# Graph attention with an expert feed-forward on one core: edge counting in smaller groups, edges and weights turned on TensorE

## The chip, the cores and the metric

One NeuronCore of a Trainium2 chip runs the whole program; nothing is shared with other cores. The metric is the device time of one execution in microseconds (us), lower is better. The time of the kernel before is the median of three runs.

## The reference, cut to what matters

A graph has 1250 nodes with 768 features each, and 40000 edges (`src`, `dst`), sorted by `dst`. Two graph attention layers are followed by a soft mixture of 64 experts with 16 slots each.

```python
def gat_layer(x, W, a_src, a_dst, bias, src, dst, heads, out_c, concat):
    h = (x @ W).reshape(n, heads, out_c)
    al_s = einsum('nhc,hc->nh', h, a_src)
    al_d = einsum('nhc,hc->nh', h, a_dst)
    e = leaky_relu(al_s[src] + al_d[dst], 0.2)
    m = segment_max(e, dst);  ex = exp(e - m[dst]);  z = segment_sum(ex, dst)
    alpha = ex / (z[dst] + 1e-16)
    out = segment_sum(h[src] * alpha[:, :, None], dst)
    return out + bias
x = x + gnn(layernorm(x), src, dst)     # 8 heads x 96, elu, then 1 head x 768
x = x + ffn(layernorm(x))               # dispatch softmax, 64 experts 768 -> 1536 -> 768, combine softmax
```

## The kernel before, in words

All tensors are float32 and live in one SBUF tensor `arena` of 53,200 words per partition (the built program puts it at byte 16,512 of a partition); names such as `CNT3`, `KEY`, `RG` are views of it at fixed word offsets. PSUM is one tensor `ps` of 8 banks. Each engine has its own instruction stream, written out by hand and tied together by semaphores; there is no scheduler. Nodes are kept as 10 tiles (`NT`) of 125 (`NP`).

**Start.** SP issues, in this order, the edges (L355, 40 groups x 8 per partition, so runs of 32 bytes), the two vectors `a` of the first layer spread over 128 partitions (L357), W1 in six pieces (L359) and x in two (L361). POOL makes the identity matrix, clears the counts (L484), takes the maximum over partitions of each group's smallest and largest destination (`partition_all_reduce`, L493) and then multiplies W1 by the `a` vectors (L501, 12 products of 128x768). DVE sums each product over a head's columns (L852), so that W1 has 8 more columns on each side and one product x.W1 gives `h`, `al_s` and `al_d`. Between these sums DVE takes mean and variance of the ten tiles of x (`stats`, L847 and L848), ACT takes the root, DVE normalises (L868) and works out the keys of the edges (L875 to L907).

**Counting.** The attention is dense: `CNT3[s, k, d]` counts the edges from node 125k+s to node d. The 40000 edges are 320 chunks of 125, one edge per partition. For each chunk two 0/1 matrices are built on DVE, `OB` (source modulo 125) and `OK` (500 columns: source tile 0 to 9 times 50 destinations), and PE multiplies them (L1325), which adds up counts in PSUM. A group is 8 chunks; its destinations lie in a window of `WIN` = 50 from the group's smallest one. After a group DVE adds the PSUM result into `CNT3` at an offset that it reads from memory (`window`, L920, and `added`, L927). If a group did not fit the window the whole would be repeated for all windows (`nwin` > 1); the destinations of 1000 neighbouring edges of this input differ by at most 33, so this does not happen. `count_pair` does 8 groups; it runs in a register loop four times (L943) and once written out. In the loop, offsets and semaphore values are registers. PE's loop (from L1307) mixes the groups with turning a normalised tile (`flip`, L1307) and multiplying it by W1 (`features`, L1316, 240 matmuls of 392 columns).

**Attention.** `NEGS` marks the pairs without an edge (L966). For each of 16 blocks (8 heads x 2 halves of the destinations) DVE takes the maximum over sources (`running_max`, L983 to L990), its shift (`shifts`, L997 to L1000), which SP spreads over partitions through DRAM (`spread_rows`, L384, L390); ACT does relu and exp (L629, L638), POOL adds the shift (L527), DVE weighs with the counts (L1028) and PE gathers (L1380). Meanwhile W2 and its vectors, which SP fetches after the last tile of h (L366, L368), are multiplied on POOL (L513) and summed on ACT (`second_vectors`, L614). POOL clears `R2B` and `RZB` (L519) only after that, and SP's first `spread_rows` waits for it (`rows_zero`). The second layer and the softmaxes follow.

**Experts.** From the end of the second layer on SP streams the experts' weights, 604 MB in 384 DMAs of 1.5 MB (L460), into a ring `RG` of three slots; PE consumes them (L1622, L1654). A slot's row is 6,144 bytes per partition and expert.

## Time and profile before

| | us |
|---|---|
| median of three runs (lowest, highest) | 2508.22 (2506.24, 2515.97) |
| the profiled execution, its own time | 2502.64 |
| its span, first to last instruction | 2500.9 |
| PE busy, DVE busy, ACT busy, POOL busy | 1773.5, 831.1, 480.9, 348.3 |
| moved by DMA | 647.98 MB, mean 259 GB/s |

The profile shows one execution; all sums are made against its span, and 1.7 us of its time lie around the span. "Idle before" a group of instructions names what its engine waited for. Instructions of the sequencer (register operations, loads of registers) carry a q behind the engine's name (DVEq); they issue the others and run ahead of the engine where nothing stops them.

### The profile page before, as it was taken

What the parts mean: (1) busy time and instruction counts of PE and PEld (TensorE: products, weight loads), DVE (VectorE), ACT (ScalarE), POOL (GpSimd) and SP (SyncE); (2) the same over time, 40 slices, a digit from 0 to 9 for tenths busy, and PEclk for the clock granted to TensorE, in tenths of its full rate; (3) what the DMA queues carried; (4) which work ended last, traced back from release to release, by engine and by line L of the source; (5) the groups of instructions that cost most, each with busy time, mean ns of one, the idle gap of its engine ahead of it and who ended that gap; (6) DMA issues with size and microseconds to landing.
All of it is one profiled execution on the core that took longest, in us unless ns stands there. A gap on an engine that the chain in (4) does not pass through costs nothing.

```text
span 2500.9 us, 22864 instructions
## 1 busy us (share of the span) xinstructions
PE 1773.5 (71%) x8951; PEld 776.5 (31%) x8951; DVE 831.1 (33%) x1378; ACT 480.9 (19%) x687; POOL 348.3 (14%) x272
## 2 busy tenths in 40 slices
PE   0799377778999888767666676667676676665666
PEld 0455234345656444322122122122122122121222
DVE  4898899995323311210110110111111111100102
ACT  0011577887322021110010010010010010000000
POOL 4000677776240000000000000000000000000000
PEclk9999697889999999888888889888988888887878
DMA  5000111111050300399999999999999999999998
GB/s 117 1 0 20 62 53 56 56 55 47 31 125 1 151 0 0 147 416 416 417 416 416 417 411 417 417 412 417 417 404 417 416 416 417 416 410 417 417 413 312
DMA packets 133968, 647.98 MB, mean 259 GB/s; under 512 B 19142, under 2 KB 22214, under 8 KB 133873
## 3 DMA queue, kind: packets, MB, share of 16 engines
q1 hardware_dynamic: 133873, 646.65, 65.1%
q8 instruction: 67, 1.10, 0.2%
q14 instruction: 28, 0.23, 0.0%
HBM read 638.80 MB, written 3.98 MB: 257 GB/s over the span
## 4 chain that ended last, share of the span: by engine, by line
DMA 45%; PE 28%; DVE 6%; ACT 5%; issue 3%; SPq 1%; POOL 0%; DVEq 0%; ACTq 0%
DMA arena<-in_L_ffn_w_dram 44%; PE ps L1654 6%; PE ps L1467 5%; PE ps L1622 5%; PE ps L1517 4%; PE ps L1431 2%; ACT ps L638 1%; PE ps L1380 1%; DVE arena L1028 1%; DVE ps L987 1%; ACT arena L629 1%; SPq L460 1%; PE ps L1545 1%; PE ps L1582 1%; DMA arena<-row_dram 1%
## 5 line engine op out<-in xcount | busy, mean ns | idle before, releaser
L1622 PE MATMUL ps<-arena 128*32 128x512 f32 x2304 | 339.7, 734 | 253.7 <-DMA arena<-in_L_ffn_w_dram 251.6
L1654 PE MATMUL ps<-arena 128*32 128x384 f32 x3072 | 356.9, 621 | 199.7 <-DMA arena<-in_L_ffn_w_dram 199.7
L1259 DVE SCALAR_TENSOR_TENSOR arena<-ps,arena 125x384 f32<-125x384 f32 x160 | 98.8, 618 | 517.0 <-PE ps L1582 514.7
L1380 PE MATMUL ps<-arena 125*97 125x313 f32 x640 | 229.1, 504 | 52.6 <-DVE arena L1028 45.5
L1654 PEld LDWEIGHTS ps<-arena 128*32 128x32 f32 x3072 | 108.3, 133 | 432.5 <-DMA arena<-in_L_ffn_w_dram 250.8
L527 POOL TENSOR_TENSOR arena<-arena 125x626 f32<-125x626 f32 x160 | 221.8, 1409 | 45.7 <-ACT arena L629 37.6
L1622 PEld LDWEIGHTS ps<-arena 128*32 128x32 f32 x2304 | 76.6, 127 | 470.7 <-DMA arena<-in_L_ffn_w_dram 279.5
L569 POOL COPY arena<-arena 128x384 f32<-128x384 f32 x14 | 6.7, 508 | 1200.1 <-PE ps L1622 1069.9
L1204 DVE RECIPROCAL arena<-ps 128x1 f32<-128x1 f32 x8 | 1.3, 168 | 505.7 <-PE ps L1545 505.7
L1380 PEld LDWEIGHTS ps<-arena 125*97 125x97 f32 x640 | 113.1, 190 | 153.8 <-DVE arena L1028 65.6
L1028 DVE SCALAR_TENSOR_TENSOR arena<-ps,arena 125x626 f32<-125x626 f32 x160 | 127.9, 801 | 29.5 <-ACT ps L638 29.5
L638 ACT ACTIVATE ps<-arena 125x626 f32<-125x626 f32 x160 | 124.3, 777 | 53.6 <-DVE arena L1028 41.5
L1467 PE MATMUL ps<-arena 125*125 125x384 f32 (+1 forms) x400 | 130.4, 486 | 0.8 <-ACT arena L661 0.8
L1545 PE MATMUL ps<-arena 125*128 125x384 f32 (+1 forms) x320 | 126.9, 524 | 2.6 <-DVE arena L1186 2.6
L629 ACT ACTIVATE arena<-arena 125x626 f32<-125x626 f32 x160 | 128.3, 803 | 0.0
L1582 PE MATMUL ps<-arena 128*125 128x384 f32 x320 | 124.2, 515 | 1.1 <-issue 1.1
L780 ACT ACTIVATE arena<-arena 128x1 f32<-128x1 f32 x8 | 1.6, 203 | 577.6 <-DVE arena L1212 577.6
L1517 PE MATMUL ps<-arena 128*125 128x512 f32 x240 | 111.9, 625 | 0.0
L987 DVE SCALAR_TENSOR_TENSOR ps<-arena,ps 125x626 f32<-125x626 bf16 x128 | 111.0, 867 | 2.2
L1325 PE MATMUL ps<-arena 125*125 125x500 f16 x320 | 80.2, 400 | 23.1 <-DVE arena L916 23.1
L916 DVE TENSOR_SCALAR arena<-arena 125x500 f16<-125x500 f16 x320 | 86.8, 345 | 18.3 <-PE ps L1325 18.2
L1467 PEld LDWEIGHTS ps<-arena 125*125 125x125 f32 x400 | 74.3, 187 | 54.3 <-ACT arena L661 1.4
(205 smaller groups left out, 1535.2 us busy)
## 6 DMA issues: line engine op xcount, KB each, us to landing
arena<-in_L_ffn_w_dram SPq DMA_DIRECT2D x384, 1536.0 KB, 16.1
arena<-in_x_dram SPq DMA_DIRECT2D x2, 3360.0 KB
arena<-al_dram SPq DMA_DIRECT2D x16, 313.0 KB, 3.9
arena<-row_dram SPq DMA_DIRECT2D x16, 312.5 KB, 3.6
arena<-in_L_gnn_W_dram SPq DMA_DIRECT2D x12, 384.0 KB, 6.3
arena<-row_dram SPq DMA_DIRECT2D x16, 273.4 KB, 4.2
out_dram<-arena SPq DMA_DIRECT2D x5, 672.0 KB
arena<-in_L_ffn_phi_dram SPq DMA_DIRECT2D x1, 3072.0 KB, 29.2
```

The lines of the kernel that those rows point to most:

```text
L527: g.tensor_tensor(RL[u % 4], RL[u % 4], R2B[b % 3][0:NP, :], ALU.add).then_inc(summed, 1)
L629: a.activation(RL[u % 4], ADB[b % 2][0:NP, :], ACT.Relu, scale=1 - SLOPE, bias=ALSU[:, k, h:h + 1]).then_inc(upper_ready, 1)
L638: a.activation(XB[u % 2], two(RL[u % 4]), ACT.Exp, bias=ALSL[:, k, h:h + 1]).then_inc(e_ready, 1)
L987: v.scalar_tensor_tensor(out=MAXB, in0=edges, scalar=al, in1=MAXB, op0=ALU.add, op1=ALU.max).then_inc(max_step, 1)
L1028: v.scalar_tensor_tensor(out=two(PR[u % 3]), in0=XB[u % 2], scalar=1.0, in1=two(CNT3[:, k, base:base + HSP]), op0=ALU.min, op1=ALU.mult).t ...
L1380: last = m.matmul(OUTB[:, f, :], H1[:, k, b % HEADS, :], PR[u % 3][:, HS2 * f:HS2 * f + HS2], start=(k == 0), stop=(k == NT - 1))
L1467: last = m.matmul(ps[0:NP, 4 + 2 * s + f, 0:HALF + f], P2[k][:, NP * i:NP * i + NP], H2[:, k, f * HALF:f * HALF + HALF + f], start=(k == 0 ...
L1517: last = m.matmul(ps[0:NP, 2 + 2 * (i % 2) + f, :], XCT[i % 2][:, k, :], PHT[:, k, 512 * f:512 * f + 512], start=(k == 0), stop=(k == KD - 1))
L1545: last = m.matmul(ps[:, b + f, 0:HALF + f], DC[:, k, :], X2[:, k, f * HALF:f * HALF + HALF + f], start=(k == 0), stop=(k == NT - 1))
L1582: m.matmul(ps[0:NP, 5 + q % NPB, 0:HALF], CTC[:, NP * i:NP * i + NP], YS[e % 4][:, f * HALF:f * HALF + HALF], start=True, stop=True).then_ ...
L1622: last = m.matmul(ps[32 * q:32 * q + 32, j, :], XGS[:, k, q, PSLOT * b:PSLOT * b + 32], RG[slot][:, q, 512 * j:512 * j + 512], start=(u == ...
L1654: last = m.matmul(ps[32 * q:32 * q + 32, 3 + f, 0:HALF], HTS[:, 2 * k + j, q, PSLOT * b:PSLOT * b + 32], RG[slot][:, q, D * j + HALF * f:D ...
```

## The change

1. **Edges by rows.** Each of `src` and `dst` comes in two DMAs of rows of 125 numbers (500 bytes), is cast to float by DVE and turned by PE (six transposes), so that chunk c is a column. 
2. **Groups.** 80 groups of 4 chunks over 25 destinations, in place of 40 of 8 over 50. `OK` has 250 columns. `OB` is built per chunk by a `tensor_scalar` of 125 columns beside each `OK`, in place of one `tensor_tensor` of 1000 columns per 8 chunks. The one-hots are built three groups ahead (`AHEAD`) into a ring of four, in place of one ahead. The destinations of 500 neighbouring edges differ by at most 17, so one pass is enough here too.
3. **Products W.a on PE.** `a` is turned into columns, W1 and W2 are turned by PE (36 transposes each) and evacuated by ACT (6 copies of 128x768 each), and multiplied by `a` (36 small matmuls each). The POOL products, the DVE and ACT sums go. All of it stands ahead of the count loop; W2 is loaded for it into `W2S`, and again to `W2A` later, after `spread_rows(1)`.
4. **Two queues.** W1, `a` and `W2S` are issued by ACT, edges and x by SP.
5. **ACT normalises** x (scale and bias per partition); DVE's `stats` are no longer mixed with the sums but stand together after the keys.
6. **The tile number** of a source comes from a multiplication and rounding (3 operations) in place of 10 comparisons.
7. **The ring** starts at word 17,952 in place of 17,936 of `arena` (`L_OFF` 7712 in place of 7696), that is at byte 88,320 of a partition in place of 88,256.
8. DVE uses one chain semaphore for parts that had several; `ri_ready` is gone.

```diff
-NGROUP = 40
+NGROUP = 80
-WIN = 50
+WIN = 25
+CHUNKS = NGROUP * ECH
+AHEAD = 3
+RINGS = AHEAD + 1
+ROUND = 12582912.0
...
-        L_OFF = 7696
+        L_OFF = 7712
...
@@ sync @@
-            for v, a in ((SRCI, src), (DSTI, dst)):
-                sp.dma_start(v, a.rearrange("(g p j) -> p g j", p=NP, j=ECH)).then_inc(edges_in, 16)
-            for v, a in zip(AVEC, (a_dst1, a_src1)):
-                sp.dma_start(...)
-            for k in range(KD):
-                sp.dma_start(W1A[:, k, :, 0:HALF], ...).then_inc(w1_in, 16)
+            for r, a in enumerate((src, dst)):
+                sp.dma_start(RAWI[r][:, 0:2, :], a[0:2 * 128 * NP].rearrange("(a p e) -> p a e", a=2, p=128)).then_inc(edges_in, 16)
+                sp.dma_start(RAWI[r][0:64, 2, :], a[2 * 128 * NP:EDGES].rearrange("(p e) -> p e", p=64)).then_inc(edges_in, 16)
...
-            sp.wait_ge(wa2_ready, 2 * KD)
             spread_al(1)
             sp.wait_ge(rows_zero, 5)
             spread_rows(0)
             spread_rows(1)
+            sp.wait_ge(h1_psum, NT)
+            for k in range(KD):
+                sp.dma_start(W2A[:, k, :, 0:HALF], ...).then_inc(w2_in, 16)
@@ scalar @@
+            for k in range(KD):
+                act.dma_start(W1A[:, k, :, 0:HALF], ...).then_inc(w1_in, 16)
+            for r, v in enumerate((a_dst1, a_src1, a_src2, a_dst2)):
+                act.dma_start(AV[KD * r:KD * r + KD, :], ...).then_inc(av_in, 16)
+            act.dma_start(W2S, W2.rearrange("(k p) d -> p k d", p=128)).then_inc(w2s_in, 16)
+            def weights_turned(n, w):
+                act.wait_ge(wT_psum, n + 1)
+                a.copy(w[:, n % KD, :], ps[:, 2 * (n % 2):2 * (n % 2) + 2, 0:HALF]).then_inc(wT_ready, 1)
+            for n in range(KD):
+                weights_turned(n, W1T)
+            act.wait_ge(wa_psum, 1)
+            a.copy(W1A[:, :, :, HALF:HALF + HEADS], ps[:, 4, 0:2 * KD * HEADS]...).then_inc(wa_ready, 1)
+            for n in range(KD, 2 * KD):
+                weights_turned(n, W2T)
+            act.wait_ge(wa_psum, 2)
+            a.copy(W2C, ps[:, 5, 64:64 + 2 * KD]...).then_inc(wa_ready, 1)
             act.wait_ge(var_ready, 1)
             a.activation(STD, STD, ACT.Sqrt).then_inc(std_ready, 1)
@@ vector @@
+            dve.wait_ge(av_psum, 1)
+            c.step(v.tensor_copy(ACOL, ps[:, 5, 0:4 * KD]))
...
-            def onehots(w, g, s):
-                v.tensor_tensor(OB[s][:, :, 0:NP], IOB[:, 0:NP]..., KEYBH[:, bass.ds(g, 1), :]..., ALU.is_equal)
+            def onehots(w, g, r):
                 for j in range(ECH):
                     dve.wait_ge(chunk_counted, (w * NGROUP + g) * ECH + (j + 1))
-                    v.tensor_scalar(OK[j], IOK, KEY[...], None,
+                    v.tensor_scalar(OB[r][:, j, 0:NP], IOB[:, 0:NP], KEYB[...], None, ALU.is_equal)
+                    v.tensor_scalar(OK[ECH * r + j], IOK, KEY[...], None,
                                     ALU.is_equal).then_inc(onehot_ready, 1)
...
                     d0 = window(g + j)
-                    if j + 1 < PER_PAIR or more:
-                        onehots(0, g + (j + 1), (j + 1) % 2)
+                    if j + AHEAD < PER_PAIR or more:
+                        onehots(0, g + (j + AHEAD), (j + AHEAD) % RINGS)
                     added(0, g + j, j % 2, d0)
-                    if more and j == PER_PAIR - 3:
-                        for s in range(2):
-                            normalise(t * 2 + (s + 2), s)
```

How the order of instructions moves is shown at two places. The first is DVE in the count loop: one group of the kernel before, from the one-hots of the next group on (the three rows of a chunk stand there eight times; ISA and REGISTER_ALU are sequencer instructions).

```order
L912 ISA
L912 TENSOR_TENSOR arena<-arena 125x8x125
L915 REGISTER_ALU
L916 ISA [waits chunk_counted]
L916 TENSOR_SCALAR arena<-arena 125x500
...
L923 ISA
L925 REGISTER_ALU [waits chunk_counted]
L927 ISA [waits group_added]
L927 TENSOR_TENSOR arena<-ps,arena 125x10x50
L920 ISA
L920 TENSOR_LOAD arena
```

The same place in the changed kernel (the five rows of a chunk stand there four times, L916 to L917).

```order
L915 ISA
L916 ISA [waits chunk_counted]
L916 TENSOR_SCALAR arena<-arena 125x125
L917 ISA
L917 TENSOR_SCALAR arena<-arena 125x250
...
L924 ISA
L926 REGISTER_ALU [waits chunk_counted]
L928 ISA [waits group_added]
L928 TENSOR_TENSOR arena<-ps,arena 125x10x25
L921 ISA
L921 TENSOR_LOAD arena
```

A chunk's own part has one more instruction for the engine and one more for the sequencer, and the part behind the chunks, which is the same in both, now comes after every 4 chunks.

The second place is ACT at the start, in the changed kernel; of the kernel before, only a table load and the root stand ahead of its loop.

```order
L582 ACT_TABLE_LOAD
L582 COPY arena<-ps 128x768 [waits wT_psum] x6
L587 COPY arena<-ps 128x12x8 [waits wa_psum]
L582 COPY arena<-ps 128x768 [waits wT_psum] x6
L591 COPY arena<-ps 128x12 [waits wa_psum]
L594 ACT_TABLE_LOAD
L594 ACTIVATE arena<-arena 125x10 [waits var_ready]
L598 ACTIVATE arena<-arena 125x768 [waits nb_ready]
```

The root (L594), which DVE waits for before it sets the windows of the count loop, now stands behind all copies of both weight matrices.

## Rows read from the trace of the kernel before

**Rows 1.** The page: DMA busy tenths and GB/s in 40 slices of 62.5 us.
```profile
DMA  5000111111050300399999999999999999999998
GB/s 117 1 0 20 62 53 56 56 55 47 31 125 1 151 0 0 147 416 416 417 416 416 417 411 417 417 412 417 417 404 417 416 416 417 416 410 417 417 413 312
```

**Rows 2.** Windows: length, busy PE, PEld, DVE, ACT, POOL, clock, DMA share, GB/s.
```profile
18.00:26.00 8.00, 0.00 (x0) 0.00 (x0) 0.00 (x0) 0.00 (x0) 0.00 (x0) 1.00 1.04 333
26.00:43.00 17.00, 0.00 (x0) 0.00 (x0) 6.68 (x7) 0.00 (x0) 14.70 (x9) 1.00 0.95 195
...
75.40:251.70 176.30, 163.68 (x624) 97.84 (x624) 157.46 (x409) 17.16 (x58) 0.00 (x0) 0.97 0.03 11
251.70:290.70 39.00, 3.60 (x13) 2.42 (x12) 33.18 (x48) 18.43 (x33) 26.42 (x20) 0.54 0.20 69
...
1034.00:2456.00 1422.00, 942.19 (x6062) 311.02 (x6064) 175.32 (x247) 86.75 (x87) 6.71 (x14) 0.86 1.01 413
```

**Rows 3.** Timeline of the start: start us, length us, engine, line.
```profile
1.24 6.11 SPq L355 DMA_DIRECT2D arena<-in_dst_dram  x1
...
28.30 15.88 POOL L501 TENSOR_TENSOR arena<-arena 128x768 f32<-128x768 f32 x9 [11.10 <-issue]
...
43.31 1.16 DVE L847 BATCH_NORM_STATS2 arena<-arena 125x6 f32<-125x384 f32 x2 [1.66 <-DMA arena<-in_x_dram]
44.74 1.16 DVE L847 BATCH_NORM_STATS2 arena<-arena 125x6 f32<-125x384 f32 x2
...
71.21 0.24 DVE L890 TENSOR_SCALAR arena<-arena 125x40 f32<-125x40 f32 x1
...
75.42 1.20 DVE L912 TENSOR_TENSOR arena<-arena 125x1000 f16<-125x1000 f16 x1
```

**Rows 4.** Groups of the count loop, 75.4 to 251.65 us: xcount, busy us, mean ns, idle before.
```profile
L916 DVE TENSOR_SCALAR arena<-arena 125x500 f16<-125x500 f16 x320 | 86.8, 345 | 18.3 <-PE ps L1325 18.2
L1325 PE MATMUL ps<-arena 125*125 125x500 f16 x320 | 80.2, 400 | 23.1 <-DVE arena L916 23.1
```

**Rows 5.** DVE's sequencer within one group: durations in ns, first and last start us.
```profile
L915 DVEq ALU_OP  x8: 40/40/40, 108.1 to 109.6; - x8
L923 DVEq ALU_OP  x1: 40/40/40, 109.8 to 109.8; - x1
L925 DVEq ALU_OP  x1: 40/40/40, 109.9 to 109.9; - x1
L915 DVEq ALU_OP  x8: 40/40/40, 111.0 to 112.5; - x8
```

**Rows 6.** Timeline of DVE over one group of the loop.
```profile
118.78 0.67 DVE L927 TENSOR_TENSOR arena<-ps,arena 125x500 f32 x1
119.36 1.19 DVE L912 TENSOR_TENSOR arena<-arena 125x1000 f16<-125x1000 f16 x1
120.47 2.16 DVE L916 TENSOR_SCALAR arena<-arena 125x500 f16<-125x500 f16 x8
122.55 0.67 DVE L927 TENSOR_TENSOR arena<-ps,arena 125x500 f32 x1
```

**Rows 7.** Timeline after the loop: the shifts of blocks 0 and 1.
```profile
268.06 1.28 DVE L998 SCALAR_TENSOR_TENSOR arena<-arena 125x5 f32<-125x5 f32 x1
269.38 1.46 DVE L999 SCALAR_TENSOR_TENSOR arena<-arena 125x5 f32<-125x5 f32 x1
270.87 1.73 DVE L1000 SCALAR_TENSOR_TENSOR arena<-arena 125x5 f32<-125x5 f32 x1
...
284.90 0.17 DVE L998 SCALAR_TENSOR_TENSOR arena<-arena 125x5 f32<-125x5 f32 x1
```

**Rows 8.** Nearest to the new work: an ACT copy, small matmuls (critical chain), short DMA rows (windows).
```profile
L614 ACT ACTIVATE arena<-arena 128x768 f32<-128x768 f32 x12 | 10.1, 843 | 14.1 <-POOL arena L513 14.1
...
636.01 8.34 PE ps L1395 x60
...
22.00:24.00 2.00, 0.00 (x0) 0.00 (x0) 0.00 (x0) 0.00 (x0) 0.00 (x0) 1.00 1.08 390
```

More of the change, by code:

```diff
@@ L872, in _ @@
-            for s in range(2):
-                normalise(s, s)
-            c.step(v.tensor_scalar(TA, SRCF, float(NP), None, ALU.is_ge))
-            for k in range(2, NT):
-                c.step(v.scalar_tensor_tensor(out=TA, in0=SRCF, scalar=float(NP * k), in1=TA, op0=ALU.is_ge, op1=ALU.add))
-            c.step(v.scalar_tensor_tensor(out=KEYB, in0=TA, scalar=-float(NP), in1=SRCF, op0=ALU.mult, op1=ALU.add))
-            c.step(v.tensor_copy(KEYBH.rearrange("p g j -> p (g j)"), KEYB))
+            c.step(v.tensor_copy(SRCF, ps[0:NP, 7, 0:CHUNKS]))
@@ new lines, in _ @@
+            dve.wait_ge(av_psum, 1)
+            c.step(v.tensor_copy(ACOL, ps[:, 5, 0:4 * KD]))
+            dve.wait_ge(mask_ready, 1)
+            for q in range(2):
+                v.tensor_tensor(A1[:, :, HEADS * q:HEADS * q + HEADS], MASK, ACOL[:, KD * q:KD * q + KD].unsqueeze(2).to_broadcast([128, KD, HEADS]), ALU.mult).then_inc(a1_ready, 1)
+            c.step(v.tensor_scalar(TA, SRCF, 1.0 / NP, 0.5 / NP - 0.5, ALU.mult, ALU.add))
+            c.step(v.tensor_scalar(TA, TA, ROUND, None, ALU.add))
@@ L880, in _ @@
+            c.step(v.tensor_scalar(TA, TA, -ROUND, None, ALU.add))
+            c.step(v.scalar_tensor_tensor(out=KEYB.rearrange("p g j -> p (g j)"), in0=TA, scalar=-float(NP), in1=SRCF, op0=ALU.mult, op1=ALU.add))
             c.step(v.tensor_scalar(KEYA.rearrange("p g j -> p (g j)"), TA, float(WIN), 1.0, ALU.mult, ALU.add))
@@ L890, in _, with stats @@
             v.tensor_scalar(D0, GAR[:, 0, :], -1.0, FLG[:, 1:2], ALU.mult, ALU.mult).then_inc(windows_ready, 1)
+            def stats(i):
+                for f in range(2):
+                    c.step(v.bn_stats(BST[:, i, f, :], X[:, i, f * HALF:f * HALF + HALF]))
+                c.step(v.bn_aggr(MV[:, i, :], BST[:, i, :, :].rearrange("p f s -> p (f s)")))
+            dve.wait_ge(x_in, 32)
+            for i in range(NT):
+                stats(i)
+            v.tensor_scalar(STD, MV[:, :, 1], EPS_LN, None, ALU.add).then_inc(var_ready, 1)
+            dve.wait_ge(std_ready, 1)
+            c.step(v.reciprocal(RSTD, STD))
+            v.scalar_tensor_tensor(out=NB, in0=MV[:, :, 0], scalar=-1.0, in1=RSTD, op0=ALU.mult, op1=ALU.mult).then_inc(nb_ready, 1)
             dve.wait_ge(windows_ready, 1)
@@ L1067, in _ @@
             elu(NBLK - 2)
-            c = Chain(dve, second_c)
             def running_max2(k):
@@ L1189, in _ @@
                             CMN[:, 1:ST].unsqueeze(2).to_broadcast([128, ST - 1, 128]), ALU.mult).then_inc(diag_ready, 1)
-            v.reciprocal(RI, RS).then_inc(ri_ready, 1)
+            c.step(v.reciprocal(RI, RS))
             def less(s):
@@ L1267, in _ @@
             less(1)
-            dve.wait_ge(ri_ready, 1)
             for p in range(2 * ST):
@@ L1300, in _, with turn_weights @@
             pe.wait_ge(ident_ready, 1)
-            pe.wait_ge(wa_ready, 2 * KD)
             pe.sem_inc(chunk_counted, OHR)
+            pe.wait_ge(edge_cast, 4)
+            for r in (1, 0):
+                for n in range(3):
+                    q = 128 if n < 2 else 64
+                    last = m.transpose(ps[0:NP, 7 - r, 128 * n:128 * n + q], RAWF[r][0:q, n, :], IDENT[0:q, 0:q])
+                last.then_inc(edgeT_psum, 1)
+            pe.wait_ge(av_in, 64)
+            m.transpose(ps[:, 5, 0:4 * KD], AV, IDENT[0:4 * KD, 0:4 * KD]).then_inc(av_psum, 1)
+            def turn_weights(n, block):
+                if n >= 2:
+                    pe.wait_ge(wT_ready, n - 1)
+                for k in range(KD):
+                    last = m.transpose(ps[:, 2 * (n % 2) + k // 3, 128 * (k % 3):128 * (k % 3) + 128], block(k, n % KD), IDENT)
+                last.then_inc(wT_psum, 1)
+            pe.wait_ge(w1_in, 16 * KD)
+            for n in range(KD):
+                turn_weights(n, lambda k, o: W1A[:, k, o // 3, 128 * (o % 3):128 * (o % 3) + 128])
+            pe.wait_ge(wT_ready, KD)
+            pe.wait_ge(a1_ready, 2)
+            for k in range(KD):
+                for o in range(KD):
+                    last = m.matmul(ps[:, 4, 2 * HEADS * k:2 * HEADS * k + 2 * HEADS], W1T[:, o, 128 * k:128 * k + 128], A1[:, o, :], start=(o == 0), stop=(o == KD - 1))
+            last.then_inc(wa_psum, 1)
+            pe.wait_ge(w2s_in, 16)
+            for n in range(KD, 2 * KD):
+                turn_weights(n, lambda k, o: W2S[:, k, 128 * o:128 * o + 128])
+            pe.wait_ge(wT_ready, 2 * KD)
+            for k in range(KD):
+                for o in range(KD):
+                    last = m.matmul(ps[:, 5, 64 + 2 * k:64 + 2 * k + 2], W2T[:, o, 128 * k:128 * k + 128],
+                                    ACOL[:, 2 * KD:4 * KD].rearrange("p (q k) -> p k q", q=2)[:, o, :], start=(o == 0), stop=(o == KD - 1))
+            last.then_inc(wa_psum, 1)
+            pe.wait_ge(wa_ready, 2)
             def flip(i, s):
```

230 lines of the change are left out of this document (97 added, 133 removed).

## The prediction

> **What bounds the kernel now.** I read the page's 40 slices first, for where the time is. From slice 18 on DMA is full at about 416 GB/s to the end [rows 1]; between 1034 and 2456 us PE is busy 942 of 1422 us and DVE 175, while DMA's share is 1.01 [rows 2]. That stage is the stream of expert weights, 604 MB. It starts when the second layer is nearly done, so what happens ahead of it only shifts it: a microsecond won before 1034 us is a microsecond of the total, and faster engines inside the stage are worth nothing. All of the change but one edit lies ahead of 291 us. I split that into three stretches by the windows and the timeline [rows 2, 3]: the start up to the first one-hot at 75.42 us, the count loop of 176.3 us, and 39.0 us up to the first weighted block. In the start no engine is full; it is a chain. In the loop PE is busy 163.7 and DVE 157.5 of 176.3 us [rows 2]: two engines nearly full that wait for each other, 18.3 and 23.1 us [rows 4].
>
> **The loop.** One group of DVE's work is 3.77 us when nothing stops it (118.78 to 122.55) [rows 6]: 0.58 for the addition until the next starts, 1.11 for `OB`, eight `OK` at 0.27. Forty of these are 151 us; 18.3 us of waits for PE and about 5 us of normalising make it 176.
>
> In the new loop the engine's own work per group of four chunks would be: `OK` of 250 columns. It has half the columns of one that starts every 0.26 us (2.08 for eight), and I take 0.20, between 0.13 (all of it proportional) and 0.26 (nothing). `OB` of 125 columns is not in the trace; I take 0.17 from the same two bounds carried on, 0.07 and 0.26. The addition of 250 columns: 0.33, between 0.29 and 0.58. So 4 x 0.37 + 0.33 = 1.8 us, 144 us for 80 groups. PE loses too: its count matmuls are half as wide, so of 80.2 us [rows 4] some 40 go, and PE is busy about 125 of the loop. Both engines would be out of the way of a loop of 150 us.
>
> But the instructions must be issued. In the loop DVE's sequencer starts a chunk's register operation every 0.22 us: eight from 108.1 to 109.6 [rows 5]. From the first one behind the chunks (109.8) to the next group's first chunk (111.0) it takes 1.17 us [rows 5]: compare values, the addition, the load of the window's offset with its checks, and `OB`. One group is 8 x 0.22 + 1.17 = 2.9 us, hidden behind 3.77 us of engine. In the changed order a chunk has one register operation and one engine instruction more. A chunk's 0.22 is a register operation for the semaphore value (0.09: L923 starts at 109.8, L925 at 109.9 [rows 5]) and one for the address with the issue (0.13, the remainder); the second `tensor_scalar` adds another 0.13. So a group is 4 x (0.22 + 0.13) + 1.17 - 0.15 (`OB`'s own part, which is in the 1.17) = **2.42 us**. That is more than the engine's 1.8: **the sequencer becomes the bound.** Sixty-four groups are in the register loop: 155 us, and 2 us of branches. The last sixteen are written out with constants, so there the engine sets the pace: 13 x 1.8 and three bare additions, 25 us. The three groups built ahead cost 3 x 1.5 = 4 us. Sum 186 us against 176.3: the loop gets **10 us longer**. Bounds: with an engine-bound loop 148 (28 shorter); with a full 0.22 us for every one-hot, 64 x 0.36 = 23 us longer still.
>
> Moving `normalise` to ACT costs nothing: ACT is busy 17.2 of 176.3 us [rows 2], ten more instructions of 0.84 [rows 8] fit, and the tile is ready two tiles ahead. What is gained on DVE (5 us) is lost in the sequencer's shadow.
>
> **The start.** The edges' 10,000 runs of 32 bytes hold SP's queue, the second DMA alone for 6.11 us [rows 3]; W1 moves from 18 to 26 us, x from 26 to 43 us at 195 GB/s [rows 2]. With rows of 500 bytes the edges are in at about 4.5 us, and x and W1 start at about 3 us, 15 us sooner. W1 ran at 333 GB/s [rows 2] and x at 195; with both in flight I take 300, so 6.2 MB land by 3 + 21 = 24 us, W1 a little ahead, 21 to 24, with `a` right behind, and `W2S` follows unseen.
>
> The Trainium skill, "DMA: Bandwidth & Descriptors", section "Issuing engines are not separate DMA queues", says that DMAs issued from several engines share the same 16 engines and that this saves only issue time. By that rule loads on two queues are worth the few microseconds of issue, and the 8.6 MB would need their 21 to 28 us whatever the queue. My sum gives the second queue nothing else.
>
> Then two chains run side by side.
> ACT and PE: 12 copies of 128x768 at 0.9 (the nearest is 0.84 from SBUF [rows 8]; bounds 0.75 and 1.3), PE's transposes behind them; 72 small matmuls at 0.14 (60 in 8.34 us [rows 8]); two small copies and a table load, 2 us. Together 10.8 + 10.1 + 2 = 23, from 22 us: the root can go at **45 us**.
> DVE and POOL: span known at 9 us; behind the maximum over partitions POOL had 11.1 us without an instruction of its own until 28.3 us [rows 3], the most that it can have taken for 80 columns; 160 columns take that or twice that, so it ends at 20 to 31. DVE's key work, 5 us, waits for `a` (it stands behind `ACOL`) and is over by 28. Then ten tiles of `stats` at 1.43 (43.31 to 44.74 [rows 3]), 14.3: 42 to 47 us. So both end at 45 or so.
> Root, reciprocal and `NB` 0.7, windows as before 3.97 - 0.2 from 71.21 to 75.42 us [rows 3] = 4.2: the first one-hot starts at 51 us, not 75.4: **24 us won.** Bounds 15 (the maximum twice as long and copies of 1.3 us) and 31.
>
> **After the loop.** POOL's 12 products beside DVE are gone. The first shift took 1.28 + 1.46 + 1.73 us while POOL multiplied, and 0.17 for the same instruction when it did not [rows 7]: 3.9 us. `spread_rows(0)` no longer waits for `rows_zero`, but DVE is busy throughout this stretch (33.2 of 39.0 us [rows 2]), so only the 3.9 counts, less 1 us because POOL's first additions now run beside the second shift: **3 us won**; bounds 0 and 6. The six loads of W2 now stand behind `spread_rows(1)`, some 4 us of SP's queue; the shifts of neighbouring blocks are 17 us apart [rows 7], so they hide; without that cover it would be 4 us once.
>
> **The rest.** The tile number by rounding saves 7 operations of DVE, which stand under the wait for the partition maximum: nothing. One chain semaphore and `ri_ready` order what program order orders: nothing. The ring I cost its new place at nothing too: the stream's rate is set by DMA, and rows of W1 of 1,536 bytes, a quarter of a ring row, already ran at 390 GB/s [rows 8] against 416 to 417 [rows 1]. Per row and engine that is 63.0 and 236 ns, so all that is fixed in a row is 5.3 ns, 2%.
>
> **Sum:** -24 + 10 - 3 = -17 us, span 2500.9 to 2484. The profiled execution was 2502.6 and the median of the runs 2508.2, so against the median I expect **2491 us**.
>
> **The rivals.**
> (a) *Engine-bound loop.* The sequencer's extra operation costs less than I read from neighbouring starts, or is hidden. Then 64 x (2.42 - 1.8) = 40 us more are won, 2451. Against it: the starts are even, 0.22 us for each chunk, while the engine is behind, so this is the sequencer's own pace. 6%.
> (b) *The ring's place makes the stream faster.* Before, each row starts 192 bytes past a multiple of 256, after it on one. If half of the fixed 5.3 ns per row is due to it, 1.1% of 1410 us = 16 us, 2475; all of it, 32. The Trainium skill ("DMA: Bandwidth & Descriptors", "How a descriptor splits into AXI transactions") says that a descriptor which doesn't start on 256 bytes fetches from the boundary below; by that, an estimate, 192 bytes in 6,144, or 3%, would go, 2447. The trace limits it: W1's short rows start off a boundary too and leave 2% for everything fixed. 13%.
> (c) *The start wins less.* The partition maximum doubles, or x lands late because both queues share it; 15 won instead of 24, 2500. 18%.
> (d) *Slower: the sequencer and the engine take turns.* Where DVE's sequencer must wait at L926 or L928 for PE's last chunk or the addition before, it can't run ahead, and each group adds the engine's tail to its own time, 0.55 us or so: 64 x 0.55 = 35 us, 2526. It decides from 2.42 + 0.27 = 2.7 us per group on. For it: now waits of DVE on PE are 18 us [rows 4]. Against: one-hots are three groups ahead, and PE has 1.6 us of work per 2.4. 10%.
> My forecast has 48%, the remaining 5% spread over both sides.
>
> **The numbers.** A measurement of this kernel can tell about 0.5%, 12.5 us, from no change. My own case runs from 2480 to 2497, with (b) down to 2470, with (c) up to 2502; 2466 to 2506 leaves out (a), most of (d). Faster by over 0.5% is my case mostly, (a) and (b): 0.67. Within it: (c) and its neighbours, 0.22. Slower: (d), 0.11.
>
> **What would show it.** In the profile after: first one-hot at 51 us (L916); loop of 186 us with DVE's sequencer even at 2.4 us per group, DVE busy about 75% of it, with hardly a wait on PE; PE's count matmuls halved; L998 to L1000 (shifted lines) short for block 0; ring at 416 to 417 GB/s. A loop under 165 us, or over 200, breaks the term on which most rests; a stream above 420 GB/s would make (b) right.

## The result, and the profile after

The changed kernel takes 2503.73 us (median of 20 runs, 2497.18 to 2512.66) against 2511.57 us for the kernel before (20 runs, 2502.24 to 2515.97): ratio 0.9971, 95% interval 0.996 to 0.9982. That is 8 us or 0.3% won, less than the 0.5% that I had set as the bound for "faster". The profiled executions lie at the two ends: before's took 2502.64 us, the changed one's 2512.66 (span 2510.9). So the traces read the stages, not the total.

Page of the changed kernel, DMA and GB/s by slices, to be laid beside [rows 1]:

```profile
DMA  5000021111113030089999999999999999999997
GB/s 142 1 1 1 17 85 50 46 56 56 40 49 92 0 151 1 0 364 422 425 425 421 425 425 414 425 425 422 424 424 425 425 419 425 425 418 425 425 407 312
```

The stream runs at 425 GB/s where it ran at 416 to 417. It starts later, though. Windows of the changed kernel (columns as in [rows 2]):

```profile
26.00:51.00 25.00, 23.80 (x134) 22.93 (x134) 16.98 (x45) 7.33 (x11) 0.00 (x0) 0.73 0.49 86
51.00:71.70 20.70, 15.47 (x90) 14.57 (x90) 3.39 (x11) 6.94 (x11) 0.24 (x1) 0.65 0.00 1
71.70:276.60 204.90, 156.69 (x623) 98.88 (x624) 150.92 (x720) 24.87 (x66) 0.00 (x0) 0.85 0.00 1
276.60:316.60 40.00, 3.92 (x16) 2.48 (x13) 31.68 (x48) 7.70 (x9) 11.22 (x10) 0.53 0.13 35
316.60:650.30 333.70, 256.55 (x857) 142.18 (x857) 292.33 (x397) 262.92 (x357) 233.26 (x169) 0.86 0.19 56
1069.00:2491.00 1422.00, 961.58 (x6186) 315.84 (x6186) 175.46 (x247) 86.76 (x87) 6.70 (x14) 0.86 1.00 419
```

Stage by stage against [rows 2, 3]: the first one-hot comes at 71.72 us instead of 75.42 (3.7 won; 24 predicted); the count loop takes 204.9 us instead of 176.3 (28.6 lost; 10 predicted); from its end to the first weighted block it is 40.0 us instead of 39.0 (3 won predicted); the attention stage behind took 9 us more in this execution; the stream starts 35.1 us later and takes 1422 us, 25 less (nothing predicted). The sum is 10 us, which is 2510.9 against 2500.9. Of the attention stage the change moves only W2's loads: in the fifteen other traces of this study it takes 323 to 333 us, 324 to 331 with the old start and loop and 323 to 333 with the new ones, so I put its 9 us down to the one execution.

**The start**, timelines of PE, ACT and DVE:

```profile
26.17 4.59 PE L1310 MATMUL ps<-arena 128*128 128x128 f32 x24
33.45 12.70 PE L1320 MATMUL ps<-arena 128*128 128x16 f32 x72 [0.89 <-ACT arena L582]
45.99 6.66 PE L1310 MATMUL ps<-arena 128*128 128x128 f32 x36
53.53 12.31 PE L1328 MATMUL ps<-arena 128*128 128x2 f32 x72 [0.89 <-ACT arena L582]
...
65.88 0.17 ACT L591 COPY arena<-ps 128x12 f32<-128x12 f32 x1 [12.40 <-PE ps L1328]
66.06 1.28 ACT L594 ACT_TABLE_LOAD   x1
67.36 0.21 ACT L594 ACTIVATE arena<-arena 125x10 f32<-125x10 f32 x1
...
36.80 1.16 DVE L884 BATCH_NORM_STATS2 arena<-arena 125x6 f32<-125x384 f32 x2 [6.25 <-DMA arena<-in_x_dram]
51.15 0.17 DVE L890 TENSOR_SCALAR arena<-arena 125x10 f32<-125x10 f32 x1
67.60 0.22 DVE L892 RECIPROCAL arena<-arena 125x10 f32<-125x10 f32 x1 [16.28 <-ACT arena L594]
```

DVE waits for x until 36.8 us, then has its statistics ready at 51.3 and waits 16.28 us for the root (L594). The root stands on ACT behind the copy of W2's products (L591), and that behind PE's chain of two turns and two times 72 small matmuls. Their pace changes on the way, as two windows within the first 72 show:

```profile
33.50:35.50 2.00, 2.00 (x19) 2.00 (x19) 0.00 (x0) 0.00 (x0) 0.00 (x0) 1.00 1.02 141
37.50:46.00 8.50, 8.50 (x42) 8.50 (x42) 7.88 (x18) 0.00 (x0) 0.00 (x0) 0.50 0.05 9
```

At a granted clock of 1.00 (2.4 GHz) one takes 0.105 us. While PE worked through them without a gap the clock fell to 0.50 (1.2 GHz), and there one takes 0.20.

**The loop**, its groups (columns as in [rows 4]), and DVE's timeline over one group and over a return to the loop's top:

```profile
L1345 PE MATMUL ps<-arena 128*125 128x392 f32 x240 | 99.8, 573 | 0.0
L916 DVE TENSOR_SCALAR arena<-arena 125x125 f16<-125x125 f16 x320 | 81.6, 255 | 45.3 <-issue 27.2 <-PE ps L1354 18.0
L1354 PE MATMUL ps<-arena 125*125 125x250 f16 x320 | 55.6, 306 | 48.7 <-DVE arena L928 46.5 <-DVE arena L917 1.6
L928 DVE TENSOR_TENSOR arena<-ps,arena 125x250 f32 x80 | 33.5, 419 | 7.8 <-PE ps L1354 7.0 <-DVE arena L928 0.8
```

```profile
111.64 0.42 DVE L928 TENSOR_TENSOR arena<-ps,arena 125x250 f32 x1
112.60 0.26 DVE L916 TENSOR_SCALAR arena<-arena 125x125 f16<-125x125 f16 x1 [0.54 <-issue]
...
114.06 0.42 DVE L928 TENSOR_TENSOR arena<-ps,arena 125x250 f32 x1
117.97 0.26 DVE L916 TENSOR_SCALAR arena<-arena 125x125 f16<-125x125 f16 x1 [3.49 <-issue]
```

One group is 2.42 us (111.64 to 114.06). After each addition DVE stands 0.54 us with nothing to run: the next one-hot is not issued yet. At the return to the loop's top it stands 3.49 us. DVE's sequencer in that stretch (durations in ns, first and last start us):

```profile
L921 DVEq FUSED_REGOPS  x4: 57/124/190, 119.5 to 122.4; - x4
L921 DVEq TENSOR_LOAD <-arena x2: 301/312/322, 119.6 to 122.0; - x2
```

So the window's offset (L921) seems to be what the engine waits for, the load of 0.3 us and the register operations around it; a run below bears this out.

**After the loop**, DVE:

```profile
276.22 0.42 DVE L928 TENSOR_TENSOR arena<-ps,arena 125x250 f32 x1 [0.41 <-DVE arena L928]
279.15 6.55 DVE L965 TENSOR_SCALAR arena<-arena 125x1250 bf16<-125x1250 uint16 x10 [2.51 <-issue]
...
298.02 0.17 DVE L997 SCALAR_TENSOR_TENSOR arena<-arena 125x5 f32<-125x5 f32 x1
```

The shift is down to 0.17 us from 1.28 [rows 7], as predicted. In its place stand 2.51 us without an instruction (behind the jump over the passes that aren't run, L946) and 6.55 us for the ten tiles of edge terms, which took 4.0 in before.

### The profile page after: what moved, and what is told of

Its sections match the earlier page's. It is cut to its first block, busy times and chain, and to the rows that moved or that the text cites. A ratio compares the mean times of both kernels' runs of the same rounds, so it can differ in the third digit from the quotient of the medians.

```text
span 2510.9 us, 24094 instructions
## 1 busy us (share of the span) xinstructions
PE 1813.0 (72%) x9174; PEld 818.9 (33%) x9174; DVE 811.9 (32%) x1677; ACT 491.4 (20%) x688; POOL 309.6 (12%) x251
## 4 chain that ended last, share of the span: by engine, by line
DMA 42%; PE 31%; DVE 6%; ACT 3%; issue 3%; SPq 1%; POOL 0%; DVEq 0%; ACTq 0%
DMA arena<-in_L_ffn_w_dram 41%; PE ps L1677 6%; PE ps L1490 5%; PE ps L1645 5%; PE ps L1540 4%; PE ps L1402 3%; PE ps L1452 2%; DVE arena L1027 1%; DVE ps L986 1%; ACT ps L651 1%; SPq L467 1%; PE ps L1568 1%; PE ps L1669 1%; PE ps L1417 1%; PE ps L1605 1%
## 5 line engine op out<-in xcount | busy, mean ns | idle before, releaser
L1645 PE MATMUL ps<-arena 128*32 128x512 f32 x2304 | 352.3, 758 | 232.5 <-DMA arena<-in_L_ffn_w_dram 230.4
L1677 PE MATMUL ps<-arena 128*32 128x384 f32 x3072 | 349.4, 610 | 192.9 <-DMA arena<-in_L_ffn_w_dram 192.9
L1345 PE MATMUL ps<-arena 128*125 128x392 f32 x240 | 99.8, 573 | 0.0
L916 DVE TENSOR_SCALAR arena<-arena 125x125 f16<-125x125 f16 x320 | 81.6, 255 | 45.3 <-issue 27.2
```

What stands on the lines that cost most here:

```text
L1645: last = m.matmul(ps[32 * q:32 * q + 32, j, :], XGS[:, k, q, PSLOT * b:PSLOT * b + 32], RG[slot][:, q, 512 * j:512 * j + 512], start=(u == ...
L1677: last = m.matmul(ps[32 * q:32 * q + 32, 3 + f, 0:HALF], HTS[:, 2 * k + j, q, PSLOT * b:PSLOT * b + 32], RG[slot][:, q, D * j + HALF * f:D ...
```

## The experiments

Every run is given with its ratio to the kernel before on the same chip; 0.001 is 2.5 us. The first four were chosen to price the three terms of the sum: the ring (costed at nothing), the loop, the start.

**The ring alone.** The kernel before with two numbers changed:

```diff
-        SM = WK + 8583
+        SM = WK + 8599
-        L_OFF = 7696
+        L_OFF = 7712
```

> The kernel before with the ring alone placed as in the change (L_OFF 7712, SM + 16). Theory A (the place of the ring sets the stream's rate): GB/s in the full slices goes from 416-417 to 425, the stream's 1447 us (first L1622 to last L1654) become about 1420, the count loop stays 176 us and the front 1034 us; the time falls by 25 to 30 us, to 0.988-0.990 of before. Theory B (the rate came from something else in the changed kernel: the queues, the shifted work, the execution): 416-417 GB/s and the time of before within 0.3%.

2482.09 us, ratio 0.9889 (0.9862 to 0.9916): **28 us won by the place alone**. The stream takes 1419 us, from PE's first matmul of it to the last, instead of 1447. Its page:

```profile
GB/s 118 1 0 11 63 46 55 57 57 47 48 99 28 58 95 0 37 425 424 425 425 425 425 425 425 425 410 422 425 423 425 425 423 425 425 425 425 425 418 308
```

**The change with the ring where it was** (L_OFF 7696):

> The changed kernel with the ring back at its old place (L_OFF 7696). Theory A: 416-417 GB/s, and all that the rest of the change costs comes out: 15 to 30 us slower than before (ratio 1.006 to 1.012). Theory B: still 425 GB/s and the changed kernel's ratio of 0.997. My prediction as it stood: 17 us faster than before (0.993).

2529.37 us, 1.0068 (1.005 to 1.0085). Without the ring the change is 17 us slower than before, and its stream is back at 416 GB/s and 1449 us. Here only `L_OFF` goes back and `SM` stays, so it is the ring and not the small tiles. Both runs agree: the ring wins 24 to 28 us, all the rest loses 17 to 21.

**Which remainder.** The changed kernel with the ring 64 and 128 bytes further on (L_OFF 7728 and 7744, SM moved along):

> The changed kernel with the ring 64 bytes further on: a row of the ring starts 64 bytes past a multiple of 256. Theory A (a row must start on a multiple of 256): the stream runs at 416 to 417 GB/s in the slices, as before the change, and takes some 1448 us from its first matmul to its last. Theory B (a multiple of 128 is enough): the same here, 416 to 417. Theory C (it is the place in the memory that matters, what lies beside the ring, and not the remainder): 425 GB/s and some 1422 us.

> The changed kernel with the ring 128 bytes further on. Theory A (multiple of 256): 416 to 417 GB/s, some 1448 us of stream. Theory B (multiple of 128): 425 GB/s and some 1422 us. Theory C (the place): 425 as well, and then the run at 64 bytes past must show 425 too.

2532.03 and 2532.93 us, one run each, 1.010 of before's median. Pages of the first and the second:

```profile
GB/s 141 1 1 1 21 82 56 56 56 46 47 76 48 39 111 0 43 416 416 417 416 417 417 416 411 417 413 417 416 404 417 417 416 416 417 415 417 417 409 299
```
```profile
GB/s 141 1 1 1 20 83 56 55 55 47 44 77 51 28 122 0 33 417 415 417 417 417 417 417 417 417 412 418 417 403 417 417 414 417 417 416 417 418 407 300
```

Their streams take 1448 and 1446 us. Only theory A stands: 64, 128 and 192 bytes past a multiple of 256 all give 416 to 417 GB/s, the multiple gives 425. The cost is there or not; it does not follow the remainder.

**The count loop written out.** The changed kernel with DVE's register loop unrolled; the engines do the same work.

```diff
-            with dve.Fori(0, NT // 2 - 1) as t:
+            for t in range(NT // 2 - 1):
```

> The changed kernel with DVE's count loop written out (all 80 groups with constants; PE, ACT and POOL as they are). Theory A (DVE's sequencer bounds the register loop at 2.42 us per group, and each return to its top costs 3 us): groups fall to the 1.75 us of the last sixteen, save where PE's features hold them; the loop goes from 205 us to 150-165, the time by 40 to 55 us (ratio to before 0.975 to 0.981). Theory C (the loop is bound by PE, whose clock is low, and the sequencer only seems to be): less than 10 us.

2468.17 us, 0.9823 (0.9804 to 0.9841), 36 us under the changed kernel. The loop takes 171.6 us, from the first one-hot at 70.7 to the end of the last addition at 242.3. Its window (which ends 0.7 us short of that) and two of its groups:

```profile
70.70:241.60 170.90, 148.42 (x616) 94.88 (x617) 144.24 (x720) 24.87 (x66) 0.00 (x0) 0.89 0.00 1
```
```profile
L916 DVE TENSOR_SCALAR arena<-arena 125x125 f16<-125x125 f16 x320 | 80.3, 251 | 4.6 <-issue 4.5
...
L928 DVE TENSOR_TENSOR arena<-ps,arena 125x250 f32 x79 | 32.5, 412 | 22.0 <-PE ps L1354 21.0 <-DVE arena L928 0.4
```

The waits for issue before L916 fall from 27.2 us to 4.5, its 18.0 us of waits named PE are gone too, and what is left is DVE waiting for PE's counts at the addition (21.0). That wait is why less came than theory A's 40 to 55 us, and why the loop stayed above its 150 to 165. Written out, the new loop is 4.9 us shorter than the old one in registers (75.8 to 252.3, 176.5 us, in the kernel with the ring alone, from the start of `OB`; the 76.9 of some expectations is the first `OK` behind it). That is all that the smaller groups give: the engine's work for eight chunks falls only from 3.77 to 2 x 1.76 = 3.52 us.

**One register load more per group**, in the changed kernel and in the old one with the ring placed:

```diff
+                v.value_load(D0I[0:1, bass.ds(g, 1)], min_val=0, max_val=NODES - 1)
                 return v.value_load(D0I[0:1, bass.ds(g, 1)], min_val=0, max_val=NODES - 1)
```

> The changed kernel, where DVE loads each group's window offset into a register twice, one load more for each of 80 groups; nothing on the engines. Theory A (DVE's sequencer is the bound of the register loop): a load takes 0.34 us and some 0.1 of checks behind it, so a group goes from 2.42 to 2.75 to 2.9 us and the loop gets 22 to 30 us longer; time 2525 to 2534. Theory B (the engine or PE is the bound and the sequencer waits inside the group anyway): the load hides, within 4 us of 2503.7.

> The kernel before with the ring placed and the same second load in its 40 groups of eight chunks. Theory A (there the sequencer needs 2.9 us of a group of 3.77, so 0.45 more hides): groups stay at 3.77 to 3.78, time within 4 us of 2482.1. Theory B (a register load stops the engine wherever it stands): 40 times 0.4, 16 us more, 2498.

In the new loop: 2540.95 us, 1.0141 (1.0121 to 1.0162), 37 us over the changed kernel by the medians, 43 by the ratios. DVE's timeline:

```profile
111.81 0.42 DVE L929 TENSOR_TENSOR arena<-ps,arena 125x250 f32 x1
113.39 0.26 DVE L916 TENSOR_SCALAR arena<-arena 125x125 f16<-125x125 f16 x1 [1.16 <-PE ps L1355]
...
114.85 0.42 DVE L929 TENSOR_TENSOR arena<-ps,arena 125x250 f32 x1
```

A group is 3.04 us instead of 2.42: one load costs 0.62, more than the 0.34 and 0.1 that I had put in, and all of it is paid. So the time lies above theory A's range, and far from theory B's. The wait is now put down to PE, though PE does the same as before; nothing but the sequencer was changed. So the 18.0 us "<-PE" before L916 in the changed kernel are the sequencer's as well: a wait that ends with PE's last count and the issue together is given to PE.

In the old loop: 2490.44 us, 0.993 (0.9906 to 0.9955). Most groups stay at 3.77 to 3.78 us, some next to PE's features get up to 0.6 longer and others shorter, and the loop is some 3 us longer in all. That bears out theory A for the loop, but the time is 8 us over the ring alone, outside both expectations. The reason stands behind the loop, and shows first in the next run.

**The old loop written out**, with the ring placed:

> The kernel before with the ring placed and DVE's old count loop (groups of eight chunks) written out instead of run over registers. Theory A (only the changed loop is bound by DVE's sequencer; in the old one it hides behind 3.77 us of engine): only the returns to the top of the loop are saved, four times 2 us, loop 165 to 171 us instead of 173.5, time 2474 to 2480. Theory B (written-out code is faster whatever the loop does, by less work in the shared parts): 25 us or more, 2457 or less.

2493.35 us, 0.9936 (0.9913 to 0.9959): **slower** by 11 us than the ring alone, which neither theory had. The loop itself is 172.8 us from the start of the first `OK` to that of the last, 0.7 shorter: at the places of the old returns a group still takes 5.6 to 5.7 us, with 1.8 of wait for PE. The loss is behind it, in DVE's and POOL's timelines:

```profile
249.64 0.68 DVE L927 TENSOR_TENSOR arena<-ps,arena 125x500 f32 x1 [0.22 <-DVE arena L927]
255.35 18.67 DVE L966 TENSOR_SCALAR arena<-arena 125x1250 bf16<-125x1250 uint16 x10 [5.04 <-issue]
273.95 1.54 DVE L969 TENSOR_SCALAR arena<-arena 125x80 f32<-125x80 f32 x1
...
254.87 22.05 POOL L513 TENSOR_TENSOR arena<-arena 128x768 f32<-128x768 f32 x12 [193.37 <-DMA arena<-in_L_gnn_a_dst_dram]
```

DVE loses 5.04 us at the jump over the passes not run (L947), and so comes to L966 just after POOL has begun the twelve products. Beside them the ten start 1.87 us apart instead of 0.40, about as long as one of POOL's takes (22.05 / 12 = 1.84). In the kernel with the ring alone L966 was done (252.30 to 256.34) before POOL began (256.53). With two loads per group DVE stopped 3.07 us in the middle of L966 and met POOL with six of ten. To tell this from written-out code as such, POOL's products were made to wait:

```diff
-            pool.wait_ge(xhat_ready, NT)
+            pool.wait_ge(neg_ready, NT)
             pool.wait_ge(w2_in, 16 * KD)
```

> The kernel before with the ring placed and the old loop written out, as in the run that came out slower than the ring alone (2493.4 against 2482.1), and POOL's twelve products of W2 wait for DVE's tenth tile of edge terms (L966). Theory A (there DVE's ten operations of 1.87 us stood beside POOL's products, which slow them from 0.48): L966 takes 4.0 us instead of 18.7 and the first weighted block comes 7 to 12 us sooner (the shifts behind meet the products instead, 4 us each); time 2481 to 2487. Theory B (written-out code itself makes the next instructions slow): L966 stays near 1.87 us each, time 2490 or more.

2486.31 us, 0.9912 (0.9886 to 0.9938); DVE:

```profile
256.61 4.04 DVE L966 TENSOR_SCALAR arena<-arena 125x1250 bf16<-125x1250 uint16 x10 [4.62 <-issue]
```

L966 is back at 4.04 us with the same written-out code ahead; theory A. The 4 us that are left over the ring alone are about the 4.62 behind the jump. The Trainium skill ("SBUF — State Buffer", section "Who interferes with whom") tells of a pair of ports that VectorE and GpSimd share, held by one instruction at a time, of copies, casts and `tensor_scalar` as forms of VectorE that can take it, and of instructions with two inputs in SBUF. The traces agree for L966 (0.40 to 1.87 us), while the maxima that read PSUM (L987) keep 0.87 us beside the same products.

**The edges alone.** The old kernel with the ring placed and only the edges' loads by rows and PE's turning of them:

> The kernel before with the ring placed and the edges loaded by rows of 500 bytes and turned on PE; products W.a, counting and loads as before. Theory A (the 10,000 short runs of the edges held the queue, so W1 and x move earlier by what they took): first one-hot at 62 to 68 us instead of 76.9 in the kernel with the ring alone, time 2469 to 2475. Theory D (the start is set by DVE's and POOL's products and by x, and the edges were hidden): first one-hot within 4 us of 76.9, time 2478 to 2484.

2476.26 us, 0.9868 (0.9834 to 0.9902), some 5 us under the ring alone; first one-hot (`OB`) at 71.7 us instead of 75.8. That lies between the two theories: the edges were 4 us of the path and no more: x had landed, and DVE's sums stood behind POOL's products, 0.74 to 0.81 us of wait at each. To win the rest the products had to go, and this the change did.

**W2 out of the start.** The changed kernel without turning W2, and with 6 products of W1 instead of 36 of W2; layer 2's attention terms are then not the reference's.

```diff
-            for n in range(KD, 2 * KD):
-                weights_turned(n, W2T)
...
-                for o in range(KD):
+                for o in range(1):
```

> The changed kernel without the turning of W2 and with 6 in place of 36 of its small products at the start (the second layer's attention terms are then not those of the reference; all else is done). Theory A (the root waits behind W2 on ACT, and its products, two passes each at 0.17 us, pace PE): the first one-hot starts at about 53 us in place of 71.7, when DVE's stats (end 51.2) take over as the last to be ready; the time falls by 16 to 20 us. Theory D (the stats or the loads were the bound anyway): less than 5 us.

2486.66 us, 0.9902 (0.9886 to 0.9919): 17 us under the changed kernel. First one-hot at 55.5 us, the root straight behind the statistics. x still lands at 36.6 us, since W2's load is still there.

**The start in another order.** a first, W2's load behind x on SP, the root ahead of W2's copies, W2's products on PE between the first six count groups (into a bank that the features of the second tile use later; W2 turned goes where W1 turned was):

```diff
+            sp.dma_start(W2S, W2.rearrange("(k p) d -> p k d", p=128)).then_inc(w2s_in, 16)
...
+            act.wait_ge(var_ready, 1)
+            a.activation(STD, STD, ACT.Sqrt).then_inc(std_ready, 1)
             for n in range(KD, 2 * KD):
                 weights_turned(n, W2T)
...
+                        if products and q < KD:
+                            product2(q)
```

> The changed kernel with its start in another order: the vectors a are loaded first, W2 for turning behind x on SP's queue, the root ahead of W2's copies on ACT, and W2's 36 products between the first six count groups. Theory A (x waited for the bytes of W2, and the root for W2's copies and products): x lands by 30 us, the root goes by 47, first one-hot at 49 to 53 us instead of 71.7, first group added 13 to 19 us sooner; time 2484 to 2491. Theory B (two queues share the 16 engines, x comes no sooner, and PE's 12.7 us of products are paid between the groups instead): 5 us or less won, 2498 to 2504.

> The same with DVE's count loop written out as well. Theory A (start and loop are independent stretches of one chain): what the two won alone adds up, 36 us of the loop (2468 against 2504) and what the reordered start wins, 13 to 19: 2449 to 2456. Theory B (PE, with products and turns in the first groups and a granted clock of 0.66 to 0.84, becomes the bound of the first part): 2460 to 2468. Both are faster than the kernel with the ring alone.

2501.79 us, 0.9977 (0.9961 to 0.9992), and with the loop written out 2463.59, 0.9823 (0.9803 to 0.9843): hardly anything, and both times in theory B's range, though x did land sooner. x landed at 31.4 us, but PE could turn W1 only from 34.7 (26.2 in the changed kernel), with the four small loads of a ahead of it, and the root stood behind W1's products: first one-hot at 63.0 and 60.3 us. So the loads went back to the changed kernel's order on ACT, W1 first, and the root one step further ahead:

```diff
+            act.wait_ge(var_ready, 1)
+            a.activation(STD, STD, ACT.Sqrt).then_inc(std_ready, 1)
             act.wait_ge(wa_psum, 1)
...
-            act.wait_ge(var_ready, 1)
-            a.activation(STD, STD, ACT.Sqrt).then_inc(std_ready, 1)
             for n in range(KD, 2 * KD):
                 weights_turned(n, W2T)
```

> The reordered start with W1 ahead of the vectors a again and the root on ACT ahead of W1A's last copy; count loop written out. Theory A (W1 landed at 34.7 us in the reordered start instead of 26.2, because the four small loads ahead took its turn on the queue, and DVE waited 13.1 us for a root that stood behind W1's products): W1 lands at 26 to 29, root at 46, first one-hot 49 to 52, time 5 to 9 us under 2463.6: 2455 to 2459. Theory B (W1 and x share the 16 engines, whatever the order): W1 at 33 or later, first one-hot 50 but PE's first count at 62 or later, time 2460 to 2466.

**2456.62 us, 0.979 (0.9769 to 0.9811), the fastest of the study**, 45 us under the changed kernel by the ratios. Timelines of PE, ACT and DVE:

```profile
22.70 6.36 PE L1313 MATMUL ps<-arena 128*128 128x128 f32 x36 [0.50 <-DMA arena<-in_L_gnn_W_dram]
29.95 13.04 PE L1323 MATMUL ps<-arena 128*128 128x16 f32 x72 [0.89 <-ACT arena L581]
53.98 1.04 PE L1359 MATMUL ps<-arena 125*125 125x250 f16 x4
...
45.35 0.21 ACT L586 ACTIVATE arena<-arena 125x10 f32<-125x10 f32 x1 [14.16 <-DVE arena L893]
...
30.80 1.16 DVE L887 BATCH_NORM_STATS2 arena<-arena 125x6 f32<-125x384 f32 x2 [4.28 <-DMA arena<-in_x_dram]
45.60 0.22 DVE L895 RECIPROCAL arena<-arena 125x10 f32<-125x10 f32 x1 [0.28 <-ACT arena L586]
```

W1 lands at 22.7 us, x at 30.8, the root waits for nothing but the statistics and goes at 45.35, the first one-hot comes at 49.7 and PE's first count at 54.0. That is theory A. PE pays the moved products between the groups: the loop is 182.0 us instead of 171.6, so of 21 us at the start 11 stay.

## Why the prediction failed, step by step

The median came out 13 us above the predicted 2491 and inside the range, but the chances had 0.67 on faster by over 0.5%, and what was measured is 0.3%. The terms were off by more than the sum shows. That the time lies in the range is luck: the ring gave 24 to 28 us that I had costed at nothing, while the start lost 20 of the 24 that I had given it and the loop cost 28 instead of 10. Without the ring the change is 17 us slower, where my sum had it 17 us faster.

- **The ring "costed at nothing": failed.** W1's short rows at 390 GB/s [rows 8], which also stood off multiples of 256, gave 5.3 ns as all that is fixed in a row. That is a bound, 2.2% or 32 us of the stream, and no reason to put the term at nothing: it is more than the 17 us of the whole forecast. The runs show 4.7 ns per row and engine (236.0 at 416.5 GB/s, 231.3 at 425), nearly all of it. Rival (b), 13%, happened: 24 to 28 us of the 32 it named at most.
  The Trainium skill ("DMA: Bandwidth & Descriptors", "How a descriptor splits into AXI transactions") says that a start off 256 bytes costs the bytes fetched from the boundary below. The runs agree that such a start costs, here at the written side. By that rule, an estimate, 64 bytes past would cost a third of 192; they cost the same 2.0%, from 425 to 416.5, and the measurement decides.
- **The loop: mechanism right, two terms mis-sized.** The sequencer is the bound, and 2.42 us per group was measured to the hundredth; written out, the engine's group is 1.75 to 1.76 us (1.8 predicted). The lost 19 us (204.9 against 186) are, from the starts of the 80 additions: three returns to the loop's top at 5.3 to 5.4 us, together 8.8 over three plain groups, where I had put 2 for branches; twelve groups of 2.76 to 2.79, at like places of each pass and for a reason that stays open (4); five of 2.65 to 3.57 that wait for PE (4); 30.2 us from the 64th addition to the 80th instead of 25, where DVE waits for PE; 5.7 instead of 4 ahead of the first addition. Some 3 us stand against them, as it is 63 groups from the first addition to the 64th, and the first two are short.
  PE was to be "busy about 125"; it is 156.7. Half of that is the count matmuls, which at half the width fell only from 400 to 306 ns (55.6 us, not 40); the other half is the features, 573 ns each at a mean granted clock of 0.85 in the loop, where they took 492 at 0.97 (99.8 us, not 82.4). Ahead of this loop PE was busy 23.8 of 25 us with small f32 matmuls, at a granted clock of 0.73, then 0.65.
- **The start, "24 won": failed at three steps.** "W2S follows unseen": it did not, its 2.3 MB shared the 16 engines, and x landed at 36.8 instead of 24; with W2 behind x it landed at 30.8. The rest is the rate: I took 300 GB/s, and up to x's landing the loads moved 250 on average in both kernels. The Trainium skill ("DMA: Bandwidth & Descriptors", "Issuing engines are not separate DMA queues") says that DMAs of several engines share the same 16. The trace agrees, at 272 GB/s for both queues between 22 and 24 us, and I had not carried this to the third load.
  "72 small matmuls at 0.14": they are 144, since a product of f32 stands twice in the trace (36 products are x72), and each took 0.17 to 0.18: 25.0 us instead of 10.1. That mean is one of two paces, 0.105 us and 0.20, at the two clocks of the windows above; my 0.14 came from a stretch at a granted clock of 0.77.
  And the root: I added up ACT's chain and did not ask what DVE needs of it, as only the order on ACT made DVE wait for W2, which the first layer doesn't need. The price and the order share these 16 us: had the products taken my 10.1 us, the root, an estimate, would have gone some 15 us sooner, 1 us behind the statistics; in the last kernel, with the order changed, the products still take 25 us and the root waits for the statistics alone.
  Rival (c) had the late x, which is the smaller part: with W2 out of the root's way, but x as late, the first one-hot comes at 55.5 us, 20 won. The wait for the root took the other 16, so 3.7 were won and not (c)'s 15; that the time came out near (c)'s 2500 is chance. What I had right was DVE's own chain behind x (14.3 us) and windows (4.1), and in the last kernel, with the three obstacles away, the root at 45 and the first one-hot at 50, as the prediction had them.
- **After the loop, "3 won": the shifts' 3.9 us came; two costs that I did not have took them back**, 2.5 us at the jump and 2.5 at L965, beside POOL's memsets (0.94 us each). The same jump costs nothing in the old kernel in registers, where L966 starts as the last addition ends (252.3 us, with the ring alone); what stands behind it here stays open. That POOL's products leave this stretch is worth more than the traces of before showed: there they began 2.0 us behind L966's end (0.2 in the kernel with the ring alone), and 18.7 us against 4.0 is the price of meeting it.
- **Rival (d), sequencer and engine taking turns, did not happen**: the groups kept 2.42 us, though the loop got as long as a rather smaller (d) would have made it. The engine-bound loop (a) exists only written out, at 171.6 us and not 148, with 21 us of waits for PE.

Put together against the kernel with the ring alone, by the traces: start 4 won (71.7 against 75.8), loop 28.4 lost (204.9 against 176.5), 1.5 won behind it (40.0 against 41.5), so 23 lost; by the ratios 21. The 2 us between are within what single executions scatter by, and were not followed.

## What to carry to other kernels

Where registers steer a loop, add up the sequencer's operations per pass beside the engine's time. Here groups of half the size took the engine's work for eight chunks from 3.77 only to 3.52 us and the sequencer's from 2.9 (the prediction's sum over rows) to 4.84. Writing the loop out gave 36 us where the sequencer was the bound; where it was hidden, it gave 0.7 us in the loop and brought 4.6 to 5.0 us behind it. Where a stage is bound by DMA, put the destination on a multiple of 256 bytes and measure this alone first; here its gain hid a loss of nearly the same size in one median. And when a chain is moved to another engine, ask for each wait on it what the waiting engine really needs: here the wait of 16 us went by a change of order, with all of the chain's work kept.

## What the runs showed of the hardware that I had not expected

- Rows of the ring, same sizes and source: 425 GB/s at 0 mod 256, 416 to 417 at 64, 128 and 192.
- A product of 128x128 by f32 in 16 columns and in 2 takes the same: 72 matmuls in 12.70 and in 12.31 us.
- One more load of a register with its bounds costs DVE's sequencer 0.62 us; a return to the top of a loop of 16 groups 2.9 us over a plain group; behind the jump over the passes not run stand 2.5 to 2.7 us in the changed kernel, in registers or written out, 4.6 to 5.0 in the old one written out, and nothing in the old one in registers. The Trainium skill ("Advanced Engine Details and Errata", section "Control Flow Timing") gives a compare-and-branch as about 108 ns, and the jump's own record is shorter still (72 ns at L947 in the old loop written out); the time stands behind it, before the next instruction of the engine.
- DVE's ten operations from uint16 to bf16: they start 0.40 us apart alone and 1.87 beside POOL's products of f32; 15 us lie between a kernel whose DVE was through 0.2 us ahead of POOL and one whose DVE came 0.5 us behind it.
